# Plain sums with fp32 edge rows of 400 bytes, register loads for four groups, four staging slots and skipped empty runs

### Which function is being tuned?

```python
for i in range(depth):                      # depth = 2
    h_self = x @ W1[i] + b1[i]
    h_nb = x @ W0[i] + b0[i]
    agg = jax.ops.segment_sum(h_nb[edge_src], edge_dst, num_segments=n)
    x = jnp.concatenate([h_self, agg], axis=-1) @ W2[i] + b2[i]
    x = x / jnp.std(x, axis=-1, ddof=1, keepdims=True)
...
messages = x[src] @ W + b
out = jax.ops.segment_sum(messages, dst, num_segments=num_nodes)
deg = jnp.clip(jax.ops.segment_sum(ones, dst, num_segments=num_nodes), 1.0, None)
return out / deg[:, None]
```

### What does the change do?

Edge rows become 96 fp32 features, a one, the key and two words of padding: 400 bytes instead of 640. In the expansion the three bf16 parts are added up in PSUM, so that a group has 24 matmuls of 96 columns instead of eight of 288, and the evictions are 384 wide per half. The registers of four groups are loaded at once, node ids and rows have four slots, and PSUM holds two groups. In the run sums each run row is one fp32 matmul instead of three bf16 ones. The plan marks runs that hold nothing with a row number beyond the table; the gather has a bound and leaves them out, and their keys match no node.

```diff
 S = S_GROUPS * SUPER
 assert (E + NT * (P - 1 + SPARE)) // P <= T and S % (2 * GROUP) == 0
-ROW_W = 320
-DEG = 3 * D
-KEY = ROW_W // 2 - 1
+ROW_W = D + 4
+DEG = D
+KEY = D + 1
 ROW_END = T * P
+NO_ROW = 1 << 20
+STAGES = 4
 E_ROWS = P
 SORT_COLS = 13
...
@@ -455,6 +460,9 @@
                 done(nc.vector.tensor_scalar(out=plan.node_first[:], in0=g.ones[0:NT, :],
                                              scalar1=g.part_no[0:NT, :], scalar2=float(P),
                                              op0=ALU.mult, op1=ALU.mult))
+                done(nc.vector.tensor_scalar(out=plan.run_end[:], in0=g.ones[0:NT, :],
+                                             scalar1=plan.run_count[:], scalar2=plan.first[:],
+                                             op0=ALU.mult, op1=ALU.add))
...
@@ -471,6 +479,15 @@
                 done(nc.vector.tensor_scalar(out=plan.super_tile[:], in0=plan.super_base[0:1, :],
                                              scalar1=1.0 / P, scalar2=None, op0=ALU.mult))
                 dve.sem_inc(run_given, 1)
+                dve.wait_ge(run_product, 6)
+                done(nc.vector.scalar_tensor_tensor(
+                    out=plan.no_run[:].rearrange(halves, h=2), in0=plan.run_no[:].rearrange(halves, h=2),
+                    scalar=1.0 / RUN, in1=b.ps_t[:, :, 0:S // 2], op0=ALU.mult, op1=ALU.subtract))
+                done(nc.vector.tensor_scalar(out=plan.no_run[:], in0=plan.no_run[:], scalar1=-0.5,
+                                             scalar2=float(NO_ROW), op0=ALU.is_ge, op1=ALU.mult))
+                done(nc.vector.tensor_tensor(plan.super_base[:], plan.super_base[:], plan.no_run[:], ALU.add))
+                done(nc.vector.tensor_tensor(plan.run_no[:], plan.run_no[:], plan.no_run[:], ALU.add))
+                dve.sem_inc(run_given, 1)
 
...
@@ -492,8 +509,8 @@
                         if r == 1:
                             reach_runs(q + 1, 0)
                 dve.wait_ge(run_starts_used, S // GROUP)
-                done(nc.vector.tensor_scalar(out=plan.run_row_i[:], in0=plan.run_row[:], scalar1=float(ROW_END),
-                                             scalar2=0.0, op0=ALU.min, op1=ALU.max))
+                done(nc.vector.tensor_scalar(out=plan.run_row_i[:], in0=plan.run_row[:], scalar1=0.0,
+                                             scalar2=None, op0=ALU.max))
                 dve.sem_inc(run_given, 1)
 
...
@@ -905,13 +923,16 @@
     assert at <= rings_at
 
     at = 2 * node
-    g.parts = take(NT * DEG // 2).bitcast(BF16).rearrange("p (n w) -> p n w", n=NT)
+    g.parts = take(NT * 3 * D // 2).bitcast(BF16).rearrange("p (n w) -> p n w", n=NT)
     g.node_onehot_t = take(GROUP * P).bitcast(BF16).rearrange("p (r k e) -> p r k e", r=2, k=GROUP)
-    g.row_build = g.acc_flat[:, 0:GROUP * ROW_W].rearrange("p (r k w) -> p r k w", r=2, k=GROUP)
+    build = STAGES * GROUP * ROW_W
+    g.row_build = g.acc_flat[:, 0:build].rearrange("p (r k w) -> p r k w", r=STAGES, k=GROUP)
+    g.spread_ids = g.acc_flat[:, build:build + STAGES * GROUP * P // 2].bitcast(BF16)\
+        .rearrange("p (r e) -> p r e", r=STAGES)
     g.rest = g.acc_flat[:, 0:NT * D].rearrange("p (n d) -> p n d", d=D)
     at = 2 * node
-    g.run_ring = take(4 * SUPER * RUN * ROW_W // 2).rearrange("p (r k w) -> p r k w", r=4, k=SUPER)
-    g.run_onehot = take(SUPER * RUN * P).bitcast(BF16).rearrange("p (r c n) -> p r c n", r=2, c=SUPER * RUN)
+    g.run_ring = take(4 * SUPER * RUN * ROW_W).rearrange("p (r k w) -> p r k w", r=4, k=SUPER)
+    g.run_onehot = take(2 * SUPER * RUN * P).rearrange("p (r c n) -> p r c n", r=2, c=SUPER * RUN)
     g.run_local = take(2 * SUPER * RUN).rearrange("p (r k s) -> p r k s", r=2, k=SUPER)
     g.super_base = take(S)
...
@@ -1927,57 +1948,70 @@
 def expand_rows(nc, g):
 
     HALF = GROUP // 2
-    rows = g.row_build.bitcast(BF16)
+    rows = g.row_build
     with ExitStack() as ctx:
-        ps_rows = ctx.enter_context(nc.psum_tensor("ps_rows", [P, GROUP, 512], F32, allow_name_mangling=True))
-        with phase(nc, "rows_loaded0", "rows_loaded1", "load_begun", "onehot_t_ready", "expanded", "tails_set",
...
+            ROUNDS = 2 * STEPS // STAGES
+
+            def load_ids(act, q, r):
+
+                act.dma_start(g.spread_ids[:, r, :],
+                              g.dloc_row_dram[0:1, bass.ds(q * (GROUP * P), GROUP * P)]
+                              .to_broadcast([P, GROUP * P])).then_inc(ids_loaded[r], 16)
 
             def keep_half(engine_copy, half, r):
 
                 tiles = slice(half * HALF, (half + 1) * HALF)
-                return engine_copy(rows[:, r, tiles, 0:DEG], ps_rows[:, tiles, 0:DEG])
+                given = ps_rows[:, r % 2, half, :].rearrange("p (k w) -> p k w", k=HALF)
+                return engine_copy(rows[:, r, tiles, 0:D], given[:, :, 0:D])
 
             @block.scalar
...
             @block.tensor
             def _(pe):
-                pe.sem_inc(kept0, 1)
-                pe.sem_inc(kept1, 1)
-                pe.sem_inc(keyed, 1)
-                with pe.Fori(0, STEPS) as i:
-                    for r in range(2):
-                        q = i * 2 + r
-                        node_tiles = load_node_tiles(nc, g, mybir.EngineType.PE, q)
+                pe.sem_inc(kept0, 2)
+                pe.sem_inc(kept1, 2)
+                pe.sem_inc(keyed, 2)
+                with pe.Fori(0, ROUNDS) as i:
+                    node_tiles = load_node_tiles(nc, g, mybir.EngineType.PE, i, size=STAGES * GROUP)
+                    for r in range(STAGES):
+                        q = i * STAGES + r
                         pe.wait_ge(onehot_t_ready, q + 1)
                         for half, kept in enumerate((kept0, kept1)):
                             pe.wait_ge(kept, q + 1)
                             for k in range(half * HALF, (half + 1) * HALF):
-                                last = nc.tensor.matmul(
-                                    ps_rows[:, k:k + 1, 0:DEG], g.node_onehot_t[:, r, k, :],
-                                    g.parts[:, bass.ds(node_tiles[k], 1), :], start=True, stop=True)
+                                at = (k % HALF) * P
+                                for part in range(3):
+                                    last = nc.tensor.matmul(
+                                        ps_rows[:, r % 2, half:half + 1, at:at + D], g.node_onehot_t[:, r % 2, k, :],
+                                        g.parts[:, bass.ds(node_tiles[r * GROUP + k], 1), part * D:(part + 1) * D],
+                                        start=part == 0, stop=part == 2)
                             last.then_inc(expanded, 1)
 
...
@@ -1988,14 +2022,16 @@
 
                 def spread_ids(i, r):
 
-                    dve.wait_ge(rows_loaded[r], (i + 1) * 16)
-                    build_onehot_t(nc, g, g.node_onehot_t[:, r], r).then_inc(onehot_t_ready, 1)
+                    dve.wait_ge(ids_loaded[r], (i + 1) * 16)
+                    nc.vector.tensor_scalar(
+                        out=g.node_onehot_t[:, r % 2].rearrange("p k e -> p (k e)"), in0=g.spread_ids[:, r, :],
+                        scalar1=g.part_no[:], scalar2=None, op0=ALU.is_equal).then_inc(onehot_t_ready, 1)
 
                 spread_ids(0, 0)
-                with dve.Fori(0, STEPS) as i:
-                    for r in range(2):
-                        q = i * 2 + r
-                        spread_ids(i + r, 1 - r)
+                with dve.Fori(0, ROUNDS) as i:
+                    for r in range(STAGES):
+                        q = i * STAGES + r
+                        spread_ids(i + (r == STAGES - 1), (r + 1) % STAGES)
                         dve.wait_ge(stored[r], (i + 1) * 16)
                         dve.wait_ge(expanded, q * 2 + 2)
                         keep_half(nc.vector.tensor_copy, 1, r).then_inc(kept1, 1)
...
             @block.sync
             def _(sp):
                 table = g.edge_rows[0:ROW_END, :].rearrange("(q k p) w -> p q k w", p=P, k=GROUP)
-                for r in range(2):
+                for r in range(STAGES):
                     sp.sem_inc(stored[r], 16)
-                with sp.Fori(0, STEPS) as i:
-                    for r in range(2):
-                        q = i * 2 + r
-                        sp.wait_ge(keyed, q + 2)
-                        sp.wait_ge(kept0, q + 2)
-                        sp.wait_ge(kept1, q + 2)
+                with sp.Fori(0, ROUNDS) as i:
+                    for r in range(STAGES):
+                        q = i * STAGES + r
+                        sp.wait_ge(keyed, q + 3)
+                        sp.wait_ge(kept0, q + 3)
+                        sp.wait_ge(kept1, q + 3)
                         sp.sem_inc(store_begun, 1)
                         sp.dma_start(table[:, bass.ds(q, 1)], rows[:, r]).then_inc(stored[r], 16)
-                for r in range(2):
-                    sp.wait_ge(stored[r], 16 * (STEPS + 1))
+                for r in range(STAGES):
```

(81 more changed lines are left out.)

### What did one profiled run look like?

One profiled execution on the slowest core, in us unless ns is written; L12 is line 12 of the kernel. 1 busy time (PEld: TensorE's weight loads), 2 busy tenths in 40 slices (PEclk: granted clock), 3 DMA queues, 4 the chain that ended last, 5 costly groups with the idle time before them and its releaser, 6 DMA issues. The chain is left out here.

```text
span 19521.4 us, 242492 instructions
## 1 busy us (share of the span) xinstructions
PE 8572.7 (44%) x55493; PEld 7168.9 (37%) x55494; DVE 10961.4 (56%) x21349; ACT 1796.7 (9%) x4271; POOL 10712.0 (55%) x10611
## 2 busy tenths in 40 slices
PE   0016100244444444453454456555345644563455
PEld 0005100244443344443444445555224522451245
DVE  8996000355555555554555566666545654665466
ACT  0000000000000000000000011111231033113300
POOL 2467775377773777747777547777104600550065
PEclk9999999555555555555555566666556755775576
DMA  0000000334443343433443433333578857875787
GB/s 7 0 1 2 1 1 12 82 104 104 104 103 68 104 104 104 104 68 103 104 105 104 80 94 99 99 99 99 136 216 243 225 149 216 250 188 158 216 252 187
DMA packets 1641217, 2192.86 MB, mean 112 GB/s; under 512 B 402376, under 2 KB 1130626, under 8 KB 1640584
## 3 DMA queue, kind: packets, MB, share of 16 engines
q0 software_dynamic: 446720, 1015.63, 22.1%
q1 hardware_dynamic: 970140, 765.62, 11.9%
q10 hardware_dynamic: 223920, 407.73, 7.7%
HBM read 1442.46 MB, written 475.96 MB: 98 GB/s over the span
## 5 line engine op out<-in xcount | busy, mean ns | idle before, releaser
L1372 POOL DMA_INDIRECT arena<-gat_table,idx_stage x5280 | 5219.3, 989 | 2383.1 <-issue 1659.4
L2058 POOL DMA_INDIRECT arena<-edge_rows,idx_stage x1728 | 1633.9, 946 | 4003.7 <-ACT idx_stage L2046 3523.2
L1300 PE MATMUL ps_sum<-arena 128*128 128x100 f32 x14080 | 3080.7, 408 | 499.6 <-DVE arena L1680 414.6
L1300 PEld LDWEIGHTS ps_sum<-arena 128*128 128x128 f32 x14080 | 2918.5, 316 | 568.3 <-issue 568.3
L1295 DVE TENSOR_TENSOR acc<-acc,ps_sum 128x100 f32 x7040 | 1808.5, 257 | 1449.6 <-issue 458.9
L1256 POOL DMA_INDIRECT arena<-kv_table,idx_stage x1760 | 1756.9, 998 | 764.4 <-issue 562.9
L1978 PE MATMUL ps_rows<-arena 128*128 x5280 | 1385.3, 444 | 1758.3 <-issue 1413.5
L1487 PE MATMUL ps_dst<-arena 128*128 x5280 | 757.3, 189 | 2626.5 <-DVE arena L1286 2397.8
L591 POOL DMA_INDIRECT edge_pairs<-pair_stage,place_stage x1664 | 1593.4, 958 | 508.2 <-issue 508.2
L2078 PE MATMUL ps_sum<-arena 128*128 128x96 bf16 (+1 forms) x20736 | 1335.1, 242 | 972.7 <-DVE acc L2111 913.9
L2078 PEld LDWEIGHTS ps_sum<-arena 128*128 128x128 bf16 x20736 | 1263.5, 120 | 1045.4 <-DVE acc L2111 984.8
(11 more groups left out here) (287 smaller groups left out, 9936.6 us busy)
## 6 DMA issues: line engine op xcount, KB each, us to landing
edge_rows<-acc SPq DMA_DIRECT2D x660, 640.0 KB, 3.5
dloc_rows<-dloc_row_dram ACTq DMA_DIRECT2D x1555, 256.0 KB
arena<-arena SPq DMA_DIRECT2D x660, 400.0 KB
arena<-gat_table,idx_stage POOLq DMA_INDIRECT x5280
arena<-kv_table,idx_stage POOLq DMA_INDIRECT x1760
arena<-edge_rows,idx_stage POOLq DMA_INDIRECT x1728
edge_pairs<-pair_stage,place_stage POOLq DMA_INDIRECT x1664, 2.1
gat_table<-arena SPq DMA_DIRECT2D x42, 350.0 KB
```

Of the source, the lines that this page charges most:

```text
L1300: last = nc.tensor.matmul(ps_sum[:, k // 4, (k % 4) * P:(k % 4) * P + width], onehot[:, r, k, :], rows[:, r, k, 0:width], start=True, stop ...
L1372: nc.gpsimd.indirect_dma_start(out=g.gat_ring[:, r, k, :], out_offset=None, in_=g.gat_table[:, :], in_offset=bass.IndirectOffsetOnAxis(ap= ...
L2058: nc.gpsimd.indirect_dma_start(out=bf16_ring[:, r, k].rearrange("p s w -> p (s w)"), out_offset=None, in_=g.edge_rows[:, :], in_offset=bas ...
```

### How long did it take before?

| | |
|---|---|
| Time, median of 3 runs | 19524.16 us (19517.58 to 19528.36) |
| The profiled execution's own time | 19523.07 us |
| Its span | 19521.4 us |
| PE busy | 8572.7 us (44%) |
| VectorE busy | 10961.4 us (56%) |
| ScalarE busy | 1796.7 us (9%) |
| GpSimd busy | 10712.0 us (55%) |
| Stores of edge_rows | 660, 640 KB each, 3.5 us from issue to landing |
| HBM read, written | 1442.46 MB, 475.96 MB |

### What was expected?

TensorE's sequencer, loading registers and computing matmul addresses, was taken to bound the expansion, and GpSimd's gather issue the run sums. 19524 + 370 (expansion) - 40 gave about 19850 us, range 19250 to 20280.

### What happened to the run time?

Change in run time: +4.5%.

The changed kernel took 20409.77 us (median of 4 runs, 20407.76 to 20414.42) against 19526.26 us (4 runs) for the kernel before, measured beside it: a ratio of 1.0453, 95% interval 1.0435 to 1.0471, so 883.5 us slower. The profiled execution has a span of 20406.8 us, 885.4 us over the span of before.

A forecast was written before the change was run, and what follows sets the result against it.

The forecast's parts named there:

- the expansion's pace: Expansion: 4.8 us a group after the change against 4.24 before, so +0.56 x 660 = +370 us.
- allowing for a load that costs less than linearly: Expansion: the joined register load might cost less than proportionally to its values, so 4.8 us a group was taken.
- The cheaper case: Expansion: the three parts share one computed address, about 2.2 us of matmuls each group and 4.4 us a group.
- the discounted middle: Expansion: 4.8 us a group, taken between 5.5 and 4.4, giving +370 us and about 19850 us in all.
- the prediction's own unfavourable case: Expansion: every matmul computes its own address, 21.9 us for four groups, 5.5 us a group.
- nothing but the sequencer sets the expansion's pace: Expansion: no exchange between engines sets the 4.24 us a group; smaller evictions, four slots and 400-byte rows only relieve waits behind it.
- a register load costs by the value: Expansion: 0.22 us a value, so 32 registers take about 7.1 or 8.4 us, against 9 to 10 in four loads.
- The strongest way to the other side: Expansion: 24 matmuls at column pace, 1.6 us, load better hidden: 3.8 us a group, about 19200 us; faster overall given 0.33.
- at most 35 us saved, unless bounds make the issue dearer: Run sums: fewer bytes and skipped runs save at most 0.02 x 1728 = 35 us; costlier bounded issue would undo it.
- The fp32 matmuls stayed hidden: Run sums: 16 fp32 matmuls replace 48 bf16 ones and stay hidden under a 5.1 us pace.

### Why was the prediction wrong?

The main cause of the 883 us is that TensorE's sequencer, not its array, paces the expansion, and that the change trebled the matmuls whose address it has to compute. In the changed kernel 24 matmuls of 96 columns are issued in 3.15 us, 0.131 us each, with one register computation each (2112 for 2112 weight loads in 500 us), where eight of 288 columns took 1.57 us: 6.3 us more in four groups, 4 x (3.15 - 1.57). It is the computed address and not the matmul that sets this pace, since with fixed addresses, at the same granted clock of 0.50, 24 such matmuls took 1.89 us. The joined load with its single loop end gives back about 0.6 us: gaps of 9.2 + 0.28 + 0.27 + 0.23 = 10.0 us in four groups instead of 2 x (2.08 + 3.21) = 10.6. The net 5.7 us are 1.4 us a group; the stages measure 5.60 against 4.24 us, and 660 groups made +901 us. Splitting the matmuls alone in the kernel before, nothing else changed, took 20470.96 us, 949 us slower.

The forecast was about 19850 us, with a range of 19250 to 20280, and the kernel took 20409.77. The way was right, slower, but 326 us were forecast and 883 came. Point by point:

- The step that failed is the expansion's pace. The prediction worked out 5.5 us a group for the case that every matmul computes its own address, and this met the 5.60 us measured. It then took 4.8 us, between this case and a cheaper one of 4.4 us in which the three parts share one address, "allowing for a load that costs less than linearly". Nothing in the trace of before bore that allowance: the two loads on VectorE's sequencer, 0.95 us for four registers and 1.83 us for eight, lie on a line through nearly zero, and to reach 4.8 us the load of 32 would have had to take 5.7 us, where it took 8.41. At 5.5 us the term is (5.5 - 4.24) x 660 = +830 us in place of +370, and the sum about 20320 us, 90 us from the measurement.
- The cheaper case was excluded by the diff itself, as the three parts have three different column offsets, and the trace has one computation per matmul. Where all three matmuls of an edge tile were made to read one part, the trace had one computation for three, and the kernel took 19546.72 us.
- The range ended at 20280 us for the same reason: it was laid around the discounted middle, and left out the prediction's own unfavourable case, about 20320 us.
- That nothing but the sequencer sets the expansion's pace was right for this change. Evictions went from 1.36 to 0.56 us, the bytes of a store from 640 to 400 KB and the slots from two to four, and the gaps stayed those of the register loads. With two slots the other engines stand close behind: joining the loads alone, in the kernel before, brought waits for the store and cost 849 us. Whether the changed kernel would be faster with loads of eight was not tried.
- That a register load costs by the value, so that joining gains hardly anything, was right. Its estimate of 8.4 us for 32 met 8.41 us, with some luck: it scaled the shortest load of eight, 2.16 us. The middle one, 2.56 us, gives 10.2 us, and the same load of 32 took 9.74 us when joined in the kernel before and 10.43 us when three matmuls shared an address.
- The Trainium skill, page "Runtime: NRT & Kernel Launch", section "Instruction fetch mechanics", says of the register loads at a kernel's start that they cost about 200 ns a register even in bulk. The loads here read an SBUF tile; the traces agree in kind and are higher, 0.23 us (1.83 us for eight) to 0.33 us (10.43 us for 32).
- The strongest way to the other side, 24 matmuls at the pace of their columns, is what happens without computed addresses. With a fixed node tile and no load 24 pairs took 1.05 to 1.89 us and the kernel 18407.33 us. It was no outcome of this change.
- In the run sums "at most 35 us saved, unless bounds make the issue dearer" was right in size: 11.0 us were saved. The gather did become dearer, 998 ns instead of 946, but the gaps between gathers shrank, and the end of a stage, from last gather to last matmul, went from 21.0 to 8.4 us where it was read. That last saving was in no term, so the size owes something to luck. Whether the bound, the skipped runs or the row size makes the 52 ns was not tried.
- The fp32 matmuls stayed hidden, as said: 16 a group under a pace of 5.2 us.

Two costs make up the expansion's round of 22.6 us, and either alone is worth much. With four registers loaded in place of 32 and all 24 computed addresses a group kept, the gap fell from 9.2 to 1.8 us and the kernel took 19155.57 us; with 32 loaded and one address for three matmuls it took 19546.72 us. With four registers loaded and one computation for eight matmuls it took 18403.56 us, 2006 us less than the changed kernel; then VectorE's one-hots, which wait for the loads of node ids, set the pace, 2.57 us a group here and 2.55 with fixed addresses.

### What carries over to other kernels?

Count the sequencer's work as you count the engine's: here an instruction whose address comes from a register cost 0.13 us with 12 columns as with 96, and a register value 0.23 to 0.33 us however many were loaded together. Where a stage waits for "issue", look at the number of addressed instructions: the same columns in eight matmuls took 4.24 us a group, and in 24 matmuls 5.67 us, with nothing else changed. When a term has been worked out from the profile, keep it unless something in the profile speaks against it; a discount for what might be cheaper is not a reading of the profile.

### What was not expected of the hardware?

- Joining register loads can cost by itself. In the kernel before, with two store slots and one PSUM buffer, joined loads turned an even stream into 10 us of silence and a burst of four groups, and the burst met the store, for which ScalarE waited 4.13 us: four groups took 22.1 us instead of 17.0, and the kernel 849 us more, though the load itself was slightly shorter.
- The granted clock of TensorE does not explain the loss. It was 0.50, the level of 1.2 GHz, in the expansions of before and after alike. In the run with a fixed node tile it was 0.77 over a window, and streams of 24 took 1.05 us at the upper level and 1.89 us at the lower; with computed addresses they took 3.15 us at the lower one. What such a stream takes at the upper level no run shows, as in all the windows read they ran at 0.50.
- The same load of 32 registers took 8.4 us in the changed kernel, 9.7 us when joined in the kernel before, and 10.4 us when three matmuls shared an address. A value cost 0.24 to 0.26 us in the three kernels where every matmul of 96 columns had its own computation (8.41 us for 32, 1.92 for eight with the matmuls split alone, 0.99 for four), and 0.30 to 0.33 us in the others (9.74 and 10.43 for 32, 2.56 for eight in the kernel before, 1.33 for four). What makes this difference stays open.
